# Attention scores as 32-row by 64-column array tiles in a decoder layer

## What was changed

Scores, transposed scores and the shift are now one matmul for each head and sequence, on 32 rows and 64 columns of the array, straight from the stacked q and k. The spread keys, their DMAs and memsets, and the waits on them are dropped. The mask is added to the scores behind them, in place of ahead, and to the transposed scores by two matmuls of its own. The maximum is turned by four matmuls to the rows at which the shift's tiles read it. Pairs of heads lie in another order in the transposed scores, and the readers of `probs` follow it.

```diff
-            def spread_keys(s, p):
-
-                if p.first < 2:
-                    sp.wait_ge(s.cleared, 1)
-                if p.first >= 2:
-                    sp.wait_ge(s.scoresT_ready, index(p, -1))
-                sp.wait_ge(s.stacked_ready, index(p, 1))
-                for h in range(4):
-                    rows = slice(SLOT * h, SLOT * (h + 1))
-                    sp.dma_start(s.key_diag[rows, p.u, :, h, :], s.stacked[rows, p.u, 1, :].rearrange("p (n k) -> p n k", k=SEQ)).then_inc(s.diag_ready[p.u], 16)
...
-            pool.memset(A.key_diag[:], 0.0)
...
-                pool.memset(B.shift[:], 0.0)
...
-                pool.memset(B.key_diag[:], 0.0).then_inc(cross_cleared, 1)
...
-                act.activation(s.shift[0:2 * HEADS, :], turned, ACT.Copy).then_inc(s.shift_ready, 1)
+                act.activation(s.shift[:], s.scores[:, 1, 0:SEQ], ACT.Copy).then_inc(s.shift_ready, 1)
...
-            def mask_scores(p):
-
-                if p.first >= 1:
-                    pe.wait_ge(A.x_updated, index(p))
-                for n in range(2):
-                    mm(A.scores[:, n, :], future, key_is, True)
+            def head_tiles():
+
+                for b in range(2):
+                    for g in range(GROUPS):
+                        for c in range(4):
+                            yield b, g, c // 2, c % 2, slice(SLOT * c, SLOT * (c + 1))
...
             def scores(s, p):
...
-                for g in range(GROUPS):
-                    for b in range(2):
-                        cols = slice(g * TOK + b * SEQ, g * TOK + (b + 1) * SEQ)
-                        last = mm(s.scores[SEQ * b:SEQ * (b + 1), g // 2, 256 * (g % 2):256 * (g % 2 + 1)],
-                                  s.stacked[:, p.u, 0, cols], s.key_diag[:, p.u, 2 * g + b].rearrange("p h k -> p (h k)"), not s.causal and g % 2 == 0)
+                for b, g, i, t, rows in head_tiles():
+                    at = (b * GROUPS + g) * SEQ
+                    last = mm(s.scores[SEQ * t:SEQ * (t + 1), i, at:at + SEQ],
+                              s.stacked[rows, p.u, 0, token_block(g, b)], s.stacked[rows, p.u, 1, token_block(g, b)], b == 0 and g == 0)
+                if s.causal:
+                    for n in range(2):
+                        half = slice(SEQ * n, SEQ * (n + 1))
+                        last = mm(s.scores[:, n, :], future[half, 0:TOK], key_is[half], False)
...
-                pe.transpose(s.scores[0:2 * HEADS, 1, 0:TOK // 2].bitcast(BF16), s.neg_max[:].bitcast(BF16), identb).then_inc(s.max_turned, 1)
+                parts = s.neg_max[:].bitcast(BF16)
+                for c in range(4):
+                    half = slice(SEQ * (c % 2), SEQ * (c % 2 + 1))
+                    last = mm(s.scores[SLOT * c:SLOT * (c + 1), 1, 0:SEQ], parts[half], identb[half, half], True)
+                last.then_inc(s.max_turned, 1)
+
+            def scoresT_tile(s, p, b, g, i, t, rows):
+                mm(s.scores[SEQ * t:SEQ * (t + 1), i, token_block(g, b)],
+                   s.stacked[rows, p.u, 1, token_block(g, b)], s.stacked[rows, p.u, 0, token_block(g, b)], b == 0 and g == 0)
+
+            def shift_tile(s, b, g, i, t, rows):
+                return mm(s.scores[SEQ * t:SEQ * (t + 1), i, token_block(g, b)], pick[rows, (b * GROUPS + g) * SEQ:(b * GROUPS + g + 1) * SEQ], s.shift[rows], False)
...
             def scoresT_first(s, p):
...
-                scoresT_bank(s, p, 0)
+                for b, g, i, t, rows in head_tiles():
+                    if i == 0:
+                        scoresT_tile(s, p, b, g, i, t, rows)
...
             def scoresT_rest(s, p):
                 pe.wait_ge(s.shift_ready, index(p, 1))
-                scoresT_bank(s, p, 1)
-                for hp in range(HPAIRS):
-                    last = mm(s.scores[:, hp // 4, (hp % 4) * TOK:(hp % 4 + 1) * TOK], shift_pick[:, hp, :], s.shift[:], False)
+                for b, g, i, t, rows in head_tiles():
+                    if i == 0:
+                        shift_tile(s, b, g, i, t, rows)
+                    else:
+                        scoresT_tile(s, p, b, g, i, t, rows)
+                for b, g, i, t, rows in head_tiles():
+                    if i == 1:
+                        last = shift_tile(s, b, g, i, t, rows)
+                if s.causal:
+                    for n in range(2):
+                        half = slice(SEQ * n, SEQ * (n + 1))
+                        last = mm(s.scores[:, n, :], key_is[half, 0:TOK], future[half], False)
                 last.then_inc(s.scoresT_ready, 1)
...
-                mask_scores(at(1))
                 scores(A, at(1))
```

More of the change, by code:

```diff
@@ L1 @@
+import itertools
 from contextlib import ExitStack
@@ L29 @@
 MAX_DECAY = 336.0
-SHIFT_ROWS = 2 * HEADS + SEQ
 LAG_CROSS = 3
@@ L49, in constants @@
     k = tok % SEQ
[L50 to L55, removed]
+    future = np.where(np.arange(SEQ)[:, None] > np.arange(SEQ)[None, :], MASKED, 0.0)
+    pick = np.zeros((2, 2, 2, 2, GROUPS, 2, 2, GROUPS, SEQ), np.float32)
+    for i, t, b, g in itertools.product(range(2), range(2), range(2), range(GROUPS)):
+        pick[i, t, i, b, g, :, b, g] = 1
     ones = np.zeros((2, SEQ, 2, 4, DH), np.float32)
@@ L72, in constants @@
         "c_half": np.eye(128, dtype=np.float16),
-        "c_bfloat": packed(BF16, np.eye(128), future, np.tile(np.eye(SEQ), (1, 8)), shift_pick.reshape(SHIFT_ROWS, HPAIRS * 128)),
+        "c_bfloat": packed(BF16, np.eye(128), np.tile(future, (2, 8)), np.tile(np.eye(SEQ), (2, 8)), pick.reshape(128, 8 * SEQ)),
     }
@@ L95, in build @@
         ident16 = sb("ident16", [128, 128], F16)
-        c_bfloat = sb("c_bfloat", [128, 128 + TOK + 8 * SEQ + HPAIRS * 128], BF16)
-        identb, future, key_is = c_bfloat[:, 0:128], c_bfloat[0:SEQ, 128:128 + TOK], c_bfloat[0:SEQ, 128 + TOK:128 + TOK + 8 * SEQ]
-        shift_pick = c_bfloat[0:SHIFT_ROWS, 128 + TOK + 8 * SEQ:].rearrange("p (h n) -> p h n", h=HPAIRS)
+        c_bfloat = sb("c_bfloat", [128, 128 + 3 * 8 * SEQ], BF16)
+        identb, tables = c_bfloat[:, 0:128], c_bfloat[:, 128:].rearrange("p (n m) -> p n m", n=3)
+        future, key_is, pick = tables[:, 0], tables[:, 1], tables[:, 2]
         w_both = sb("w_both", [128, 8 * D])
@@ L173, in attention_state @@
             s.stacked = sb(f"{n}_stacked", [128, 2, 2, GROUPS * TOK], F16)
-            s.key_diag = sb(f"{n}_key_diag", [128, 2, 2 * GROUPS, 4, SEQ], F16)
             s.values = sb(f"{n}_values", [128, 2, 8, 4, 2 * DH])
             s.neg_max = sb(f"{n}_neg_max", [128, HEADS])
-            s.shift = sb(f"{n}_shift", [SHIFT_ROWS, TOK], BF16)
+            s.shift = sb(f"{n}_shift", [128, SEQ], BF16)
             s.probs = sb(f"{n}_probs", [128, HPAIRS * TOK])
@@ L203, in attention_state @@
             s.x_updated = sem(f"{n}_x_updated")
-            s.diag_ready = [sem(f"{n}_diag_ready{u}") for u in range(2)]
             return s
@@ L291, in spread_keys @@
             @for_live_pairs
-            def spread_keys(s, p):
-                if p.first < 2:
-                    sp.wait_ge(s.cleared, 1)
-                if p.first >= 2:
-                    sp.wait_ge(s.scoresT_ready, index(p, -1))
-                sp.wait_ge(s.stacked_ready, index(p, 1))
-                for h in range(4):
-                    rows = slice(SLOT * h, SLOT * (h + 1))
-                    sp.dma_start(s.key_diag[rows, p.u, :, h, :], s.stacked[rows, p.u, 1, :].rearrange("p (n k) -> p n k", k=SEQ)).then_inc(s.diag_ready[p.u], 16)
-            @for_live_pairs
             def store(p):
@@ L316, in step @@
                 load_context(at(2))
-                spread_keys(A, at(1))
-                spread_keys(B, at(3))
                 store(at(7))
@@ L337, in clear_cross @@
                 pool.memset(B.slots[:], 0.0)
-                pool.memset(B.shift[:], 0.0)
-                pool.memset(B.values[:], 0.0)
-                pool.memset(B.key_diag[:], 0.0).then_inc(cross_cleared, 1)
+                pool.memset(B.values[:], 0.0).then_inc(cross_cleared, 1)
                 pool.wait_ge(cross_cleared, 1)
@@ L505, in take_shift @@
                     act.wait_ge(s.scoresT_ready, index(p))
-                turned = s.scores[0:2 * HEADS, 1, 0:TOK // 2].bitcast(BF16)
-                act.activation(s.shift[0:2 * HEADS, :], turned, ACT.Copy).then_inc(s.shift_ready, 1)
+                act.activation(s.shift[:], s.scores[:, 1, 0:SEQ], ACT.Copy).then_inc(s.shift_ready, 1)
             @for_live_pairs
@@ L536, in take_stacked @@
                     act.wait_ge(s.scoresT_ready, index(p, -1))
-                    act.wait_ge(s.diag_ready[p.u], half_count(p, 64, -1))
                 act.activation(s.stacked[:, p.u].rearrange("p a n -> p (a n)"), s.lin.bitcast(F16), ACT.Copy).then_inc(s.stacked_ready, 1)
@@ L606, in _ @@
             dve.wait_ge(self_loaded, 48)
-            dve.tensor_copy(A.shift[32:64, :], future[0:32, :])
-            dve.tensor_copy(A.shift[64:96, :], future[32:64, :])
             split_weights(w_self16, w_self)
```

(15 more changed lines are left out.)

## The computation

```python
def reference(x, ctx, ...):
    x = x + self_attention(layernorm(x), ...)
    x = x + cross_attention(layernorm(x), ctx, ctx, ...)
    x = x + ffn(layernorm(x), ...)
    return x

# self-attention, per head
scores = einsum('bhqd,bhkd->bhqk', q_rot, k_rot) / sqrt(dh)
scores = scores + decay_bias
scores = where(causal, scores, -inf)
out = einsum('bhqk,bhkd->bhqd', softmax(scores), v)
# cross-attention is the same without rotation, decay and mask, with biases
```

## The kernel as it stood

| | |
|---|---|
| median of 3 runs | 788.57 us (788.09 to 790.21) |
| profiled execution's own time, its span | 790.01 us, 788.2 us |
| one step in the steady state | 11.17 us |
| busy in the stretch of 400.00 to 411.17 us | PE 10.76, PEld 8.42, DVE 9.81, ACT 9.60, POOL 7.91 us |
| clock granted to TensorE there | 1.00 of full |
| instructions on PE | 14018 |
| key spreads, DMA issues | 256 for each attention, 32.0 KB each, 2.0 us to landing |
| chain that ended last, by engine | ACT 37%, issue 20%, PE 20%, DVE 12%, POOL 8%, DMA 1% |

### One profiled run, no edit

One profiled execution on the slowest core, in us unless ns is written; L12 is line 12 of the kernel. 1 busy time (PEld: TensorE's weight loads), 2 busy tenths in 40 slices (PEclk: granted clock), 3 DMA queues, 4 the chain that ended last, 5 costly groups with the idle time before them and its releaser, 6 DMA issues.

```text
span 788.2 us, 35203 instructions
## 1 busy us (share of the span) xinstructions
PE 705.2 (89%) x14018; PEld 549.0 (70%) x14018; DVE 638.7 (81%) x1721; ACT 620.3 (79%) x1606; POOL 524.5 (67%) x1116
## 2 busy tenths in 40 slices
PE   0468999999999999999999999999999999999963
PEld 0246777777777777777777777777777777777752
DVE  3446888888888888888888888888888888888752
ACT  1347888888888888888888888888888888888741
POOL 5435677767766676767776776767776777677533
PEclk9989999999999999999999999999999999999985
DMA  5223122222222221222222121222222122212110
GB/s 168 57 66 82 33 37 37 40 41 38 35 38 43 38 35 37 42 40 36 36 40 43 37 36 37 43 38 35 38 42 41 36 37 39 44 35 38 33 22 11
DMA packets 167444, 33.52 MB, mean 43 GB/s; under 512 B 142064, under 2 KB 166768, under 8 KB 167280
## 3 DMA queue, kind: packets, MB, share of 16 engines
q1 hardware_dynamic: 166416, 29.73, 20.0%
q10 hardware_dynamic: 864, 1.53, 0.5%
HBM read 10.25 MB, written 4.19 MB: 18 GB/s over the span
## 4 chain that ended last, share of the span: by engine, by line
ACT 37%; issue 20%; PE 20%; DVE 12%; POOL 8%; DMA 1%; SPq 0%; DVEq 0%; ACTq 0%; POOLq 0%
PE psum L777 12%; ACT cross_stacked L538 7%; ACT cross_values L476 6%; PE psum L834 5%; ACT self_values L476 4%; ACT ffn_tanh L521 4%; POOL self_split L374 3%; ACT self_inputsT L447 3%; POOL self_split L372 3%; DVE cross_qk L694 3%; ACT self_slots L462 3%; PE psum L784 3%; DVE self_normed L667 3%; DVE ffn_normed L667 2%; ACT cross_slots L464 2%
## 5 line engine op out<-in xcount | busy, mean ns | idle before, releaser
L411 POOL TENSOR_TENSOR ffn_hidden<-ffn_hidden 128x384 f16<-128x384 f32 x64 | 58.8, 918 | 121.4 <-ACT ffn_hidden L529 121.4
L538 ACT ACTIVATE cross_stacked<-psum 128x1024 f16<-128x1024 f16 x64 | 65.5, 1023 | 55.9 <-PE psum L834 55.9
L701 DVE TENSOR_REDUCE self_neg_max<-psum 128x16 f32<-128x1024 f32 x64 | 78.4, 1225 | 33.0 <-PE psum L777 32.8
L701 DVE TENSOR_REDUCE cross_neg_max<-psum 128x16 f32<-128x1024 f32 x64 | 78.4, 1225 | 12.3 <-PE psum L777 11.8
L538 ACT ACTIVATE self_stacked<-psum 128x1024 f16<-128x1024 f16 x64 | 65.5, 1023 | 23.3 <-PE psum L834 23.3
L512 ACT ACTIVATE self_probs<-psum 128x1024 f32<-128x1024 f32 x64 | 66.0, 1031 | 1.3 <-PE psum L777 1.2
L512 ACT ACTIVATE cross_probs<-psum 128x1024 f32<-128x1024 f32 x64 | 65.5, 1023 | 2.0 <-PE psum L777 1.7
L713 DVE RECIPROCAL self_inv_sum<-psum 128x128 f32<-128x128 f32 x64 | 60.5, 945 | 7.4 <-PE psum L777 7.4
L348 POOL TENSOR_TENSOR rstd<-var_eps,minus_half 128x3 f32<-128x3 f32 x71 | 61.1, 860 | 5.5
L713 DVE RECIPROCAL cross_inv_sum<-psum 128x128 f32<-128x128 f32 x64 | 60.9, 952 | 0.4 <-PE psum L777 0.3
L730 DVE SCALAR_TENSOR_TENSOR ffn_gated<-ffn_tanh,psum 128x384 f32<-128x384 f32 x64 | 35.5, 554 | 26.9 <-ACT ffn_tanh L521 26.8
(11 more groups left out here) (141 smaller groups left out, 2220.7 us busy)
## 6 DMA issues: line engine op xcount, KB each, us to landing
self_key_diag<-self_stacked SPq DMA_DIRECT2D x256, 32.0 KB, 2.0
cross_key_diag<-cross_stacked SPq DMA_DIRECT2D x256, 32.0 KB, 2.0
context<-in_ctx SPq DMA_DIRECT2D x64, 64.0 KB, 2.2
out_x<-x_all SPq DMA_DIRECT2D x64, 64.0 KB, 1.8
x_all<-in_x SPq DMA_DIRECT2D x3, 896.0 KB, 6.4
x_all<-in_x SPq DMA_DIRECT2D x1, 832.0 KB, 12.2
w_int<-in_w_int ACTq DMA_DIRECT2D x1, 576.0 KB, 7.8
c_bfloat<-in_c_bfloat ACTq DMA_DIRECT2D x1, 448.0 KB, 5.7
```

The costliest lines, as they stand in the source:

```text
L411: pool.tensor_tensor(F.hidden16[:, 1], F.hidden[:], F.hidden16[:, 0], ALU.subtract).then_inc(F.hidden_low, 1)
L538: act.activation(s.stacked[:, p.u].rearrange("p a n -> p (a n)"), s.lin.bitcast(F16), ACT.Copy).then_inc(s.stacked_ready, 1)
L701: dve.tensor_reduce(s.neg_max[:], s.scores.rearrange("p b (h k) -> p (b h) k", k=SEQ), AX.X, ALU.max, negate=True).then_inc(s.max_ready, 1)
```

## Expected

The prediction took a ring of short waits between engines, mostly through ScalarE, to bound the kernel; 0.25 us a step over 64 pairs added 16 us, less 2 us at the start, giving about 802 us, between 781 and 838 us.

## Timing with the edit

The edit cost 3.0% of the run time.

The kernel after took 812.36 us (median of 4 runs, 809.67 to 816.26), the kernel before 789.39 us (4 runs, 788.09 to 790.46): a ratio of 1.0296, with a 95% interval of 1.0244 to 1.0347. The change makes the kernel slower by 3%. The two profiled executions have spans of 808.8 and 788.2 us.

The account below looks back on a forecast made before the run.

Parts of the forecast that it names:

- the ring of waits: Chain of short waits between engines, through ScalarE for most of an 11.17 us step, entering TensorE for projections and transposes.
- 0.25 us a step: Net lengthening put on each step after other waits absorb part of the delays; over 64 pairs 16 us.
- TensorE off the path before, and no room to win there: Steady state: key spreads and transfers start 4 us or more before TensorE needs them, so removing them shortens no wait.
- About 0.4 us late ahead of the next input's turn: Some 0.7 us more TensorE work ahead of that turn, where TensorE had waited 0.27 us, leaves about 0.4 us late.
- about 0.2 us in the other half: Cross half: delay that can pass on, as ScalarE's exponent started only 0.04 us after its scores were done.
- 18 ns for each small tile: Price from a sweep of 32 small tiles in 0.57 us; 32 score tiles would cost 0.57 us for 0.36 us.
- 0.05 to 0.1 us for a change of shape: TensorE's cost for each of about eight more array-shape changes in a step, from a 0.10 us weight-load pause.
- The second mask, some 0.3 us: Causal half: two added 512-column matmuls, some 0.3 us, ahead of the turn of the next input.
- the 802 us: Predicted kernel time, between 781 and 838 us; chances 0.25 faster, 0.2 within 0.3%, 0.55 slower.
- 2 us off the start: Start of the kernel: 2 us taken off the forecast; removing smaller memsets was said to save a few microseconds, not sized.

## Afterwards

### Why the prediction was right

The kernel became slower for two reasons. By their places in the trace, the changes of the array's shape hold up the ring of waits: the undisturbed step rose from 11.13 to 11.33 us in the profiled executions (11.6 us over 56 middle steps), and on the way to the cross half's exponent three such changes cost 0.47 us more than the same places before, while the small tiles saved 0.22 us. And TensorE now needs about 355 matmuls in a step for 219 and runs out of code: pauses at the edges of blocks of 256 instructions go with the 7.8 us that single steps took more. The first four and last three steps and the end took 4.7 us more, and the earlier start gave back 3.6 us. That the pauses hang on the number of matmuls is shown: with 211 wider matmuls a step in the same array shapes the kernel took 794.28 us with no pauses. Its step was 11.21 us, so 0.12 us of each step can be saved on the tiles; the changes of shape stayed.

The prediction named the path and the direction. That its 0.25 us a step came so near is in part luck: it priced the tiles too high and the changes of shape too low, gave the second mask an effect on the step that it hardly has, and had no term for the pauses.

- **TensorE off the path before, and no room to win there: right.** The prediction said that the removed key spreads shortened no wait of the steady state and that the ring of waits went through ScalarE for most of a step. ScalarE had the largest share of that chain, 37%, not most of it. After the change TensorE's share went from 20% to 48%, and transposed scores and shift stand in the chain.
- **About 0.4 us late ahead of the next input's turn, about 0.2 us in the other half: right in place, the first too large.** Counted from the turn of the self half's maximum, the input's turn came at 2.34 us for 2.07 us, 0.27 us later; the 0.23 us of idle time ahead of it is put down to GpSimd, but its piece had then been done for 0.19 us (0.05 us before), so it is TensorE that was late. Counted from the turn of the slots, the cross half's exponent came at 2.30 us for 2.11 us, 0.19 us later. A step became 0.21 us longer where 0.25 us had been put.
- **18 ns for each small tile: too much.** 32 score tiles in four places of the array took 0.36 us of loads, 8 ns from start to start (0.26 us for 31 steps, the last load's 0.10 us taken off), and 16 in two places 0.33 us, 15 ns. The 18 ns came from float32 tiles of another shape. The score tiles cost what the wide matmuls before had cost, and transposed scores and shift less.
- **0.05 to 0.1 us for a change of shape: too little.** Loads that had run without a gap from the turn of the slots to the transposed scores now start 0.11 us after the last one ended (407.92 to 408.03 us); 0.04 us pass on the way back (408.36 to 408.40 us), and 0.12 us into the next tiles (408.77 to 408.89 us). As the loads had overlapped there before, the three places cost 0.47 us more together, some 0.15 us each. The Trainium skill, "TensorEngine Tiling (Array Packing)", Key Properties, states that a change of tiling mode drains TensorE; the trace agrees, with these pauses.
- **The second mask, some 0.3 us: right in size, not in effect.** Left out, it brought the undisturbed step from 11.33 to 11.31 us alone, and added to the kernel before it cost 0.03 us a step, since another ring through the cross half is almost as long.
- **Missing: the program's own transfers.** No term of the sum stood for them, and they are two fifths of what the middle steps lost. That the time came out 10 us above the 802 us is mostly this; the two ends of the run, 4.7 us longer, are the next largest part. One transfer of 16384 bytes carries some 127 matmuls with their weight loads, and where TensorE is through with these before the next block has arrived, it waits. The Trainium skill, "Advanced Engine Details and Errata", ISA Cache, gives 16 KB and 256 instructions for one cache line; the trace agrees, with transfers of that size and pauses 256 instructions apart, or a whole multiple, to within one.
- **2 us off the start: too small.** It was 3.6 us; the first four and last three steps and the end took more than that again.

What stays open: no run kept the small tiles and took the changes of shape away, so that these cause the waits is read from their places, and from their staying when the tiles became fewer; with wide tiles and no second mask the step was still 0.085 us above that before. And no run lengthened the program without also adding time on TensorE: that loading makes the pauses rests on their places at every 256 instructions, on the landings ahead of them, and on their going from 52 to 23 to none as the program shrank from 2.93 to 2.47 to 1.75 MB. What lengthened the two ends of the run was not looked into.

### What to carry to other kernels

Count instructions and changes of the array's shape, not only columns: replacing a few wide matmuls by many small ones left TensorE's busy time where it was and still cost 3%, though the small ones themselves passed faster. A pause inside a group of equal instructions that nothing ended is a sign of program loading; whether such pauses lie whole blocks of 256 instructions apart tells it from other causes, and the spacing of the instruction queue's transfers says how near a kernel is to it. And where two rings of waits are almost equally long, taking work from one of them shows nothing, which doesn't mean that the work is free.

### What the runs showed of the hardware that was not expected

- TensorE can run out of code in a straight program: with transfers of 16384 bytes starting 4.03 us apart (median) there were 52 pauses, with 4.81 us apart 23, with 6.42 us apart none. A pause ended 1.2 to 1.8 us after a landing, and after the change all 51 distances between pauses were whole multiples of 256 instructions, to within one.
- Small tiles in four places of the array started 8 ns apart, in two places 15 ns.
- From one weight load to the next, a change from 128 rows and columns of the array to 32 by 64 took 0.20 us, and one back 0.15 us; from group to group without it, 0.06 us and 0.03 to 0.10 us at the same places before (median; behind float32 loads 0.31 us for 0.11 us).
- An empty instruction on TensorE took some 65 ns; four ahead of each of 64 matmuls in a step took a kernel from 789.52 to 1817.45 us.
- Two 512-column matmuls on the two 64-row halves of the array ran side by side: 0.39 us for both after the change, for 0.60 us on the same rows before.
